# A Mamba-2 and FP4 layer on eight cores: 128-row decay operands, D times x by ScalarE, spread row constants, w_x split off VectorE, one rounding step, x in four loads

## The edit

- The row constants (dt bias, A_log, down bias) are spread over 128 partitions by the DMA; the matmul and the copy that did it go. -exp(A_log) is made by ScalarE.
- x is loaded in four transfers of one tile.
- The high part of w_x's B and C columns is rounded by ScalarE, both low parts are made by GpSimd; VectorE did three of these.
- The decay matmuls read 128 rows with zeros in the other sequence's rows, in place of 64 rows.
- D times x is written to PSUM by ScalarE (`seed`), four activations a chunk; the 16 skip matmuls (32 passes) and the diagonal go.
- FP4 rounding is one VectorE step in place of two, and its clamp is on GpSimd.
- The orders of the engines change as shown.

```diff
-            for s in range(SEQS):
-                sp.dma_start(xin[:, 2 * s:2 * s + 2, :], x_v[:, 2 * s:2 * s + 2, :]).then_inc(ld_x[s], 16)
+            for t in range(TILES):
+                sp.dma_start(xin[:, t, :], x_v[:, t, :]).then_inc(ld_x[t], 16)
...
+            sp.dma_start(spread[:, :], rows.unsqueeze(0).broadcast_to([P, N_ROWS])).then_inc(ld_rows, 16)
...
-                pool.wait_ge(cs_in, 3)
+                pool.wait_ge(cs_in, 1)
+            def clamp(w):
+                pool.wait_ge(q_step[w], Q_UNIT)
+                pool.tensor_scalar(q_c[w][:, :], q_c[w][:, :], FP4_TOP, -FP4_TOP, ALU.min, ALU.max).then_inc(q_step[w], 1)
+            pool.memset(cs_s[:, :, :].bitcast(F32), 0.0).then_inc(const_step, 1)
             rstd_norm(0, 0)
             rstd_norm(0, 1)
+            low_bc()
+            low_x(0)
+            low_x(1)
             split_z(0)
             split_z(1)
-            diagonal()
...
             chunk_in(2)
+            clamp(0)
             rstd_gated(1)
...
             residual_bias(0)
+            clamp(1)
             rstd_gated(3)
...
+            def seed(c):
+                if c == 0:
+                    act.wait_ge(silu, XT)
+                    act.wait_ge(zs, KI)
+                if c >= 2:
+                    act.wait_ge(yg_ok, c - 1)
+                for m in range(KI):
+                    last = act.activation(ps_y[c % 2][:, tok(m)], xbc[:, X_TILE + m, tok(c)], ACT.Copy, scale=d_skip[:, m:m + 1])
+                last.then_inc(seeded, 1)
+            round_bc()
             round_xn(0)
-            keep_rows()
             round_xn(1)
             round_x(0)
             round_x(1)
+            exp_a()
...
             chunk_decay(0)
+            seed(0)
             chunk_decay(1)
+            seed(1)
             chunk_turned(1)
...
             chunk_decay(4)
+            seed(2)
             squares(1)
             squares(2)
             chunk_turned(3)
             chunk_decay(5)
+            seed(3)
...
-                    last = pe.matmul(ps[:, :], cs_s[r, tok(i if i == j else SEQ_TILES)],
-                                     cs_heads[r, j, half * 512:half * 512 + 512], start=True, stop=i != j)
+                    last = pe.matmul(ps[:, :], cs_s[:, s, tok(i if i == j else SEQ_TILES)],
+                                     cs_heads[:, j, half * 512:half * 512 + 512], start=True, stop=i != j)
                 pe.wait_ge(xdt_ok[c], 1)
+                pe.wait_ge(seeded, c + 1)
-            pe.wait_ge(const_step, 9)
+            pe.wait_ge(const_step, 2)
             stay_warm(WARM_UP)
-            spread_rows()
-            stay_warm(1)
-            stay_warm(1)
-            stay_warm(1)
             turn_tile(0, 0, ps_xn, xnT)
             turn_tile(0, 1, ps_xn, xnT)
+            stay_warm(1)
             turn_tile(0, 2, ps_xn, xnT)
             turn_tile(0, 3, ps_xn, xnT)
-            stay_warm(4)
+            stay_warm(2)
...
             chunk_turn(0)
-            skip(1)
-            skip(0)
             chunk_turn(1)
...
             chunk_decay(4)
-            skip(2)
             chunk_y(2)
...
             turn_x2(0)
-            skip(3)
             chunk_y(3)
...
-            def q_up(w):
-                dve.tensor_scalar(bits, bits, HALF_STEP, None, ALU.add).then_inc(q_step[w], 1)
-            def q_cut(w):
-                dve.tensor_scalar(bits, bits, STEPS, None, ALU.bitwise_and).then_inc(q_step[w], 1)
+            def q_step_down(w):
+                bits = q_c[w][:, :].bitcast(I16)
+                dve.wait_ge(q_step[w], Q_CLAMP)
+                dve.tensor_scalar(bits, bits, ON_FP4, ON_FP4, ALU.add, ALU.subtract).then_inc(q_step[w], 1)
...
+            q_abs(0)
+            q_amax(0, 0)
+            decayed(0)
             chunk_in()
-            q_abs(0)
-            decayed(dve, 0)
-            q_amax(0, 0)
...
             q_to_unit(0)
             decayed(3)
             gate(1)
-            q_clamp(0)
             residual(0)
-            q_up(0)
-            q_amax(1, 3)
-            q_cut(0)
+            q_amax(1, 4)
             moments2(0)
+            q_floor(1)
+            mean_square(1)
+            q_step_down(0)
+            aggregate(1, 0)
+            decayed(4)
             q_from_unit(0)
-            mean_square(1)
-            q_amax(1, 4)
-            aggregate(1, 0)
-            gate(2)
             residual(1)
             moments2(1)
-            q_floor(1)
-            normalise(1, 0, x1)
+            gate(2)
             q_scales(1)
             aggregate(1, 1)
-            decayed(dve, 4)
-            decayed(dve, 5)
+            normalise(1, 0, x1)
+            decayed(5)
             mean_square(2)
```

More of the change, by code:

```diff
@@ L46 @@
 E_X = HEADS + CONV
-SHARED = ()
 WARM_UP = 8
@@ L58 @@
 SUMS = SEQ_TILES + 1
-POOLED = ()
 PARTS = 4
@@ L69 @@
 EXPONENT = 0x7F80
-LIFT, FP4_TOP, HALF_STEP, STEPS = 2.0**13, 6.0 * 2.0**-14, 0x100, -0x200
+LIFT, FP4_TOP = 2.0**13, 6.0 * 2.0**-14
+ON_FP4 = 1.5 * 2.0**32
 Q_LEVELS = 5
@@ L76 @@
 Q_SCALES = Q_AMAX + 3
-Q_UNIT, Q_CLAMP, Q_UP, Q_CUT, Q_DONE = (Q_SCALES + i for i in range(1, 6))
+Q_UNIT, Q_CLAMP, Q_STEP, Q_DONE = (Q_SCALES + i for i in range(1, 5))
 E_BC = HEADS + 2 * D_STATE
 N_ROWS = 2 * HEADS + D
[L82 to L89, removed]
 def block_of(b):
     return b // len(BLOCKS), *BLOCKS[b % len(BLOCKS)]
-def pooled(b):
-    s, i, j = block_of(b)
-    return s in POOLED and i != j
 def heads(ap):
@@ L152, in mamba_ffn_layer @@
         row_keep, row_low, row_s, row_l, row_one = (params[:, i:i + 1] for i in range(params.shape[1] - 5, params.shape[1]))
-        row_in = sb("row_in", [1, N_ROWS])
         spread = sb("spread", [P, N_ROWS])
-        dtb = spread[:, 0:HEADS]
+        dtb, a_log = spread[:, 0:HEADS], spread[:, HEADS:2 * HEADS]
         dnb = spread[:, 2 * HEADS:]
@@ L180, in mamba_ffn_layer @@
         cs = sb("cs", [P, SUMS * P])
-        cs_s = sb("cs_s", [P, SUMS * P], F32R)
+        cs_s = sb("cs_s", [P, SEQS, SUMS * P], F32R)
         cs_l = sb("cs_l", [P, SEQ])
@@ L185, in mamba_ffn_layer @@
         xdt = sb("xdt", [P, TILES, D_INNER])
-        diag_d = sb("diag_d", [P, KI, P])
         decay = sb("decay", [P, 2, HEADS * P])
         gmat = sb("gmat", [P, len(BLOCKS), HEADS * P])
-        cb_across = sb("cb_across", [P, SEQS, P])
         yg = sb("yg", [P, 2, D_INNER])
@@ L212, in mamba_ffn_layer @@
             wz_h, wz_l = tmp("wz_h", [P, KD, D_INNER], F32R), tmp("wz_l", [P, KD, D_INNER], F32R)
-            tap_b = tmp("tap_b", [P, 1, TOKENS])
             q_raw = [tmp("up_raw", [P, NQ]), tmp("dn_raw", [P, NQ])]
@@ L231, in mamba_ffn_layer @@
         ps_x = [ps_m0, ps_m1, ps_d, ps_t1]
-        ps_rows = ps_s[:, 0:N_ROWS]
         ps_dt = ps_t0[:, 0:TILES * 2 * HEADS].rearrange("p (t b h) -> p t b h", t=TILES, b=2)
@@ L241, in mamba_ffn_layer @@
         ps_down = [[ps_m0[:, 0:D], ps_m1[:, 0:D]], [ps_z1[:, 0:D], ps_d[:, 0:D]]]
-        ld_x = [sem("ld_x0"), sem("ld_x1")]
+        ld_x = [sem(f"ld_x{t}") for t in range(TILES)]
         ld_wbc, ld_wx, ld_wz, ld_params, ld_rows = sem("ld_wbc"), sem("ld_wx"), sem("ld_wz"), sem("ld_params"), sem("ld_rows")
@@ L248, in mamba_ffn_layer @@
         const_step, ident_ready = sem("const_step"), sem("ident_ready")
-        rows_out, rows_kept, a_exp, a_ready = sem("rows_out"), sem("rows_kept"), sem("a_exp"), sem("a_ready")
+        a_exp, a_ready = sem("a_exp"), sem("a_ready")
         wbchi, wbclo = sem("wbchi"), sem("wbclo")
@@ L267, in mamba_ffn_layer @@
         cs_hi, cs_in, dtx, x2hi, gelu = sem("cs_hi"), sem("cs_in"), sem("dtx"), sem("x2hi"), sem("gelu")
-        xtok, ex, sq, cb_kept = sem("xtok"), sem("ex"), sem("sq"), sem("cb_kept")
-        tap_in, dt_ok, cs_spread = [sem(f"tap_in{j}") for j in SHARED], sem("dt_ok"), sem("cs_spread")
+        xtok, ex, sq, seeded = sem("xtok"), sem("ex"), sem("sq"), sem("seeded")
+        dt_ok, cs_spread = sem("dt_ok"), sem("cs_spread")
         rs = [sem("rs1"), sem("rs2")]
-        diag_ok, rsy, x1b_ok = sem("diag_ok"), sem("rsy"), sem("x1b_ok")
+        rsy, x1b_ok = sem("rsy"), sem("x1b_ok")
         g_ok = [sem(f"g_ok{b}") for b in range(ALL_BLOCKS)]
@@ L293, in split_low, with per_block, q_blocks @@
                                  ALU.subtract).then_inc(glo[s][p], 1)
[L295 to L308, removed]
+        def per_block(ap):
+            return ap.unsqueeze(1).broadcast_to([P, HEADS, P])
         def low(engine, dst, src, high):
             return engine.tensor_tensor(dst, src, high.bitcast(F32), ALU.subtract)
-        def q_blocks(w, order="p t q b", q=q_x):
-            return q[w][:, :].rearrange(f"p (t q b) -> {order}", q=QBLOCK, t=(KF, KD)[w])
+        def q_blocks(w, q=q_x):
+            return q[w][:, :].rearrange("p (t q b) -> p t q b", q=QBLOCK, t=(KF, KD)[w])
         def q_spread(scale, w):
@@ L326, in _ @@
             out_v = out.rearrange("(t p) d -> t p d", p=P)
-            for s in range(SEQS):
```

(169 more changed lines are left out.)

## The program it belongs to

```python
h = layernorm(x); zxbcdt = h @ W_in.T                       # 256 -> 512 z, 768 xBC, 8 dt
xBC = silu(causal_conv4(xBC)); x, B, C = split(xBC); dt = softplus(dt_raw + dt_bias)
y = (B.C * decay(dt * -exp(A_log)) * dt) applied to x  +  D_param * x    # 8 heads of 64, causal
x1 = x_in + rmsnorm(y * silu(z)) * rms_w @ W_out.T
q, s = quantize_to_mxfp4(w)            # blocks of 32: scale 2**(floor(log2(amax)) - 2), codes of E2M1
out = x1 + gelu(layernorm(x1) @ (q*s)_up + up_bias) @ (q*s)_down + down_bias
```

## Where the time went without the edit

| what | value |
|---|---|
| device time, median of 3 runs | 84.78 us (84.41 to 84.95) |
| span of the profiled execution, slowest core | 82.6 us (cores 80.3 to 82.6) |
| PE busy | 76.1 us, 92% |
| DVE (VectorE) busy | 64.4 us, 78% |
| ACT (ScalarE) busy | 43.6 us, 53% |
| POOL (GpSimd) busy | 34.5 us, 42% |
| chain that ended last | PE 78%, issue 7%, POOL 7%, ACT 3% |

### Profiler output for the unedited kernel

The page is one execution under the profiler, slowest core; times in us unless marked ns, Lnnn a source line. Parts: engine busy times, 40 slices in busy tenths (PEclk is TensorE's granted clock), DMA queues, the critical chain, the costliest instruction groups (busy, mean ns, idle before and its releaser), DMA issues.

```text
span 82.6 us, 1487 instructions; the slowest of 8 cores (80.3 to 82.6 us)
## 1 busy us (share of the span) xinstructions
PE 76.1 (92%) x548; PEld 65.1 (79%) x548; DVE 64.4 (78%) x127; ACT 43.6 (53%) x79; POOL 34.5 (42%) x56
## 2 busy tenths in 40 slices
PE   0899999999999989999999999999999969999950
PEld 0886999988777855957697886999899939999940
DVE  0276689899999996997949997979789888997030
ACT  6000291529996499559910701645595789945000
POOL 5435029954204940067009104279106705925400
PEclk9999999999999999999999999999999999999999
DMA  0989999970000000000000000000000000000303
GB/s 0 222 154 270 312 315 325 317 256 15 0 0 0 0 0 0 4 0 0 0 8 0 0 0 0 4 12 0 0 0 0 0 0 8 0 0 0 127 0 127
DMA packets 2905, 5.11 MB, mean 62 GB/s; under 512 B 337, under 2 KB 2130, under 8 KB 2642
## 3 DMA queue, kind: packets, MB, share of 16 engines
q1 hardware_dynamic: 2898, 5.02, 20.8%
HBM read 4.50 MB, written 0.52 MB: 61 GB/s over the span
## 4 chain that ended last, share of the span: by engine, by line
PE 78%; issue 7%; POOL 7%; ACT 3%; DVEq 1%; DVE 1%; POOLq 0%
PE ps_d L819 9%; PE ps_d L656 8%; PE ps_z L806 7%; PE ps_m L774 5%; POOL cs_heads L357 5%; PE ps_z L792 5%; PE ps_m L889 4%; PE ps_d L825 4%; PE ps_z L875 4%; PE ps_m L671 3%; PE ps_m L777 3%; PE ps_m L875 2%; PE ps_t L744 2%; PE ps_z L889 2%; PE ps_t L875 2%
## 5 line engine op out<-in xcount | busy, mean ns | idle before, releaser
L656 PE MATMUL ps_d<-ident 128*128 128x128 f32 x30 | 7.0, 414 | 2.4 <-POOL ident L438 2.4
L376 POOL TENSOR_TENSOR rstd_y<-rstd_y,minus_half 128x1 f32<-128x1 f32 x4 | 3.2, 806 | 14.0 <-DVE rstd_y L1092 14.0
L656 PEld LDWEIGHTS ps_d<-ident 128*128 128x128 f32 x30 | 6.4, 318 | 3.1 <-POOL ident L438 2.4
L1067 DVE SCALAR_TENSOR_TENSOR xbc<-ps_m,params,xbc 128x510 f32<-128x510 f32 (+2 forms) x12 | 8.3, 741 | 0.4 <-ACT xbc L482 0.4
L527 ACT ACTIVATE decay<-ps_m 128x512 f32<-128x512 f32 x10 | 5.4, 595 | 4.9 <-PE ps_m L774 4.0
L819 PE MATMUL ps_d<-wout,yg 128*128 128x256 f32 x32 | 7.8, 386 | 0.0
L819 PEld LDWEIGHTS ps_d<-wout,yg 128*128 128x128 f32 x32 | 5.8, 190 | 1.0 <-issue 0.2
L371 POOL TENSOR_TENSOR xdt<-x_tok,dt 128x512 f32<-128x512 f32 x3 | 3.1, 1041 | 7.5 <-ACT x_tok L520 7.5
L806 PE MATMUL ps_z<-gmat,xdt 128*64 128x128 f32 x96 | 6.2, 278 | 0.0
L671 PE MATMUL ps_m<-xn_h,wx_p 128*128 128x256 f32 (+1 forms) x24 | 5.7, 322 | 0.0
L357 POOL TENSOR_TENSOR cs_heads<-params,cs_l 128x1024 fp32r<-128x1024 f32 x2 | 3.8, 1902 | 4.7 <-DVE cs_s L1058 4.7
(11 more groups left out here) (183 smaller groups left out, 235.0 us busy)
## 6 DMA issues: line engine op xcount, KB each, us to landing
up_raw<-up_q SPq DMA_DIRECT2D x1, 1024.0 KB, 10.8
dn_raw<-down_q SPq DMA_DIRECT2D x1, 1024.0 KB, 13.0
xin<-x SPq DMA_DIRECT2D x2, 256.0 KB, 3.9
wx<-w_x SPq DMA_DIRECT2D x1, 512.0 KB, 7.2
wz<-w_z SPq DMA_DIRECT2D x1, 512.0 KB, 8.2
wout<-w_out SPq DMA_DIRECT2D x1, 512.0 KB, 13.7
out<-outb SPq DMA_DIRECT2D x4, 128.0 KB, 1.7
wx<-w_x SPq DMA_DIRECT2D x1, 264.0 KB, 5.7
```

The source lines that it names most:

```text
L656: pe.matmul(bank[:, 0:P], ident[:, :], ident[:, :], start=True, stop=True)
L1067: dve.scalar_tensor_tensor(a[:, :, back:], p[:, :, 0:SEQ - back], cw[:, j, TAPS - 1 - back:TAPS - back], a[:, :, back:], ALU.mult, ALU.add ...
```

## On the chip

Run time went up by 16.8%.

| what | before | after |
|---|---|---|
| device time, median | 84.64 us | 99.08 us |
| ratio to before | | 1.168 (95% interval 1.160 to 1.176) |
| span of the profiled execution, slowest core | 82.6 us | 97.2 us |
| PE busy | 76.1 us, 92% | 77.9 us, 80% |
| DVE busy | 64.4 us, 78% | 65.6 us, 68% |

A forecast was written before the change was run, and what follows sets the result against it. The prediction took TensorE to bound the kernel (92% busy, 78% of the chain of waits). It summed 84.8 + 2.0 (late out_proj(3)) - 0.5 (last third) = 86.3 us, range 84.2 to 87.6.

The forecast's parts named there:

- The head gains 1.2 us: At the head, without the spread matmul and half the eight filler passes ahead, the first projections start about 1.2 us sooner.
- A seed takes 0.8 to 0.9 us: ScalarE's four activations of 128 columns, replacing the skip matmuls, were estimated at 0.8 to 0.9 us a chunk.
- seed 2 stands behind the exponential and chunk 2 waits for it: Seed 2 follows block 4's exponential (1.09 us from 45.54); chunk 2 was expected at 46.3 to 46.6, where it started before.
- TensorE stands 1.7 us for the up weights: Rounding step, block 4's mask product and last weights product come behind mean_square(1), ending at 53.5; TensorE waits 1.7 us.
- out_proj(3) starts some 2 us late: Gate 2 comes near 55.0 and holds squares, exponential, mask product and chunk 3; out_proj(3) then starts some 2 us late.
- The last third may give back half a microsecond: The last third of the kernel is TensorE's alone; its waits there may give back half a microsecond.

## Review

### Why the prediction was wrong

The prediction said 86.3 us (84.2 to 87.6), slower by over 1% with 0.62. The direction came true; the kernel takes 99.08 us, 14.4 more, where 1.5 were forecast.

The main cause is that the change opens waits in TensorE's list, and that TensorE's clock drops to its lower level behind them. Filling the five longest waits of the changed kernel with useless matmuls, and taking none away, brought it from 99.08 to 91.62 us: about 7.5 of the 14.4 us are the clock. The rest is the waits themselves. Of the largest, 4.2 us ahead of the first decay matmul, some 3 us come from one line: GpSimd starts its 3.85 us of cs_heads after the first operand step of VectorE, and two of the steps beside it take 1.92 and 1.90 us in place of 0.3 to 0.4. Putting GpSimd behind all of them left 0.9 us of this wait and brought 99.08 to 94.74 us, a part of it by way of the clock.

Point by point:

- Missing: the clock. The sum counted waits at their length and put what follows them at nothing. Behind the wait ahead of the first decay, from 38.9 to 47.4 us, the granted clock was 0.61 on the slowest core, with 39 passes done, and 1.00 on another, with 65. The Trainium skill, "TensorE: Matmul & The Clock Gate", section "What's actually happening", says that the array runs at 1.2 GHz when it has lately been idle and at 2.4 when busy; the traces agree, with 3.54 us at a granted clock of 0.55 for eight passes of out_proj(1) that take 1.92 at 1.00.
- Missing: the lock, by which a VectorE step stands still while a GpSimd instruction runs. The prediction didn't ask what VectorE does beside GpSimd's earlier start. The kernel before with that one line changed takes 88.99 us, 5% more. The Trainium skill, "SBUF — State Buffer", section "Who interferes with whom", states that VectorE in a two-port mode, which tensor_scalar can enter, and GpSimd block each other: whichever issues first has the shared ports for its whole instruction, and the other stands. It also states that a VectorE instruction with at most one SBUF input and no such mode does not contend. The traces agree: the steps end about when the GpSimd instructions do, and three convolution steps, which read PSUM and one SBUF input, took 2.05 us beside cs_heads before and 2.06 us after it in the changed kernel. The trace of the kernel before had a sign of it: at 13.55 us a tensor_scalar of 8 columns took 1.25 us and ended with a GpSimd subtraction of 1.61 us.
- "The head gains 1.2 us": the first projections did start sooner, at 10.6 us in place of 11.7. But the warm-up filler, no longer than before, ended at 5.1 us and TensorE had nothing until 6.8, waiting 2.7 us in all for the normalised x; the 24 passes then took 4.64 us in place of 2.83. The gain became a loss of 0.8 us by the next stage. With more filler they took 2.83. Two things lie behind the loss. One is the lock again: two of the steps that normalise x took 1.72 us in place of 0.73, beside the subtraction of 1.46 us that the change gave to GpSimd; no run undid this alone. The other is the pace of TensorE, for which the row of the granted clock is no guide here: it read 0.57 from 10.6 to 15.6 us on the slowest core and 1.00 on another, yet that one took 3.79 us for the same 24 passes, with its pairs at 0.63 us up to 12.6 us and at 0.40 after.
- "A seed takes 0.8 to 0.9 us": 1.24 us. The step itself, that seed 2 stands behind the exponential and chunk 2 waits for it, was right: a wait of 2.4 us. With the skip matmuls put back in place of the seeds the kernel took 93.37 us, although TensorE had some 3.8 us more to do.
- "TensorE stands 1.7 us for the up weights": 2.2 us, by the mechanism told. The rounding step, the mask product and the last product of the up weights did come behind mean_square(1), and took 3.1 us from it, where 3.2 were reckoned.
- "out_proj(3) starts some 2 us late": it started 14.6 us late, at 73.75 in place of 59.15 us, as the other waits ahead of it, the clock and the lock were not in the sum.
- "The last third may give back half a microsecond": it gave nothing, since from the start of out_proj(3) to the end of the last matmul it is about 20.2 us before and 20.4 after.

Of the cores that kept their clock, median spans were 81.7 us in the kernel before, 88.7 in the changed one with the waits filled, 85.8 with the operand steps ahead of GpSimd as well, and 83.3 with skips, weights' order and operand steps put back (and filler left only at the head and ahead of the first decay). What makes up the last 1.6 us stays open. In that last kernel TensorE still waited 1.4 us for VectorE's dA rows, 1.3 us for the second chunk turn and 0.9 us for a gate on a core at full clock; none was tried.

### What to carry to other kernels

On a kernel whose TensorE is never idle, count what each wait that a change opens costs behind it too: here one of 1.9 us, opened alone in the kernel before, cost 4.2 us of device time, and 36 filler matmuls won 7.5 in the changed one. Before an instruction of GpSimd is let start sooner, look at what VectorE does in its length; a wait that seems too strict may be what keeps the two apart. Work moved to a less busy engine pays only if it doesn't land in that engine's own chain, as the seeds did.

### What the runs showed of the hardware

- A float32 tensor_scalar of VectorE from SBUF to SBUF that starts beside a running GpSimd tensor_tensor of 1.9 us took 1.90 to 1.93 us in place of 0.33 to 0.42, on 64 and on 128 partitions. GpSimd's own instructions were slowed little: 3.85 us for two, against 3.76.
- The one that started first went on. Where VectorE was first, GpSimd stood: its step of one column for rstd_y took 1.47 us when it started 0.2 us behind a VectorE tensor_tensor of 1.22 us, and 0.56 us otherwise (kernel before, 43.17 and 50.60 us).
- The new GpSimd clamp (128x2048, f16, 1.89 us) does the same to a small tensor_tensor with its inputs in SBUF, 0.18 us otherwise. GpSimd, and then VectorE:

```profile
52.73 1.89 POOL L383 TENSOR_SCALAR up_c<-up_c 128x2048 f16<-128x2048 f16 x1
```

```profile
53.25 1.41 DVE L1084 TENSOR_TENSOR q_top<-dn_c 128x64 bf16<-128x64 bf16 x1
```

- With the same wait of 1.9 us ahead, one core's clock read 0.69 in the 9 us that followed and another's 1.00. So the same wait was followed by the drop on some cores and not on others, and the slowest core of eight sets the time.
- A gain that I hadn't expected: at the full clock, a pair of decay matmul and mask matmul followed each other in 0.42 and 0.32 us with 64 rows (before), and in 0.23 and 0.23 with 128 rows (after). Two 64-row ones in a row took 0.66 us against 0.68 with 128 rows, so it is the pairs with the 128-row mask that gain; why was not tried. It is 0.28 us a pair, by estimate some 2 us over the eight pairs, and hidden by the losses.
